# Permuted list places, one list scatter a step, and normed rows of 4,160 bytes

### What is the reference?

```python
# 10,000 nodes, 10,000 edges, 1,024 features, float32
h = layernorm(x) @ W
e = exp(-leaky_relu(al[src] + ar[dst], 0.1))
h_prime = segment_sum(e[:, None] * h[dst], src) / (segment_sum(e, src)[:, None] + 1e-5)
x = x + elu(h_prime)
y = layernorm(x)
scores = softmax(y @ gate_w + gate_b)
weights, indices = top_k(scores, 2)                # 8 experts, 2 a node
shared = mean of 2 shared SwiGLU experts (hidden 64)
x = x + shared + sum(weights * chosen two of 8 SwiGLU experts)
```

### Which lines change?

Four things change together. Places within a block of 128 list entries are permuted, so that places that follow one another lie 64 bytes apart. The four list scatters of a group are issued one in each of four steps (GpSimd's sequence of a step: gather, power, count, list). Rows of `normed` become 1,040 floats (4,160 bytes), and the weights and numbers are stored as 16 floats (64 bytes) instead of 4 a row. `ids` shares the storage of `in_class`, and the loop bounds move for the two more steps of the tail.

```diff
-ROUTE_STEPS = 28
+ROUTE_STEPS = 31
+LINES = 8
+LINES_BITS = 3
+LINE_BITS = 4
-XR = D + 4
+XR = D + 16
-ROUTE_LOOP = (TL - 11) // 4
-ROUTE_FROM = 3
+ROUTE_LOOP = (TL - 13) // 4
+ROUTE_FROM = 5
...
-                chosen = tile(route, "chosen", [P, GROUP, 4])
+                chosen = tile(route, "chosen", [P, GROUP, XR - D])
+                place_i = tile(route, "place_i", [P, 3, GROUP], i32)
-                ids = tile(route, "ids", [P, P], i32)
+                ids = in_class[:, 0:2, :].rearrange("p i c -> p (i c)").bitcast(i32)
...
-            def write_list(g):
+            def copy_tokens(g):
                 wait(pool, S["list_written"], g * (16 * GROUP))
                 pool.sem_inc(S["copies_begun"], 1)
                 order.done(pool.tensor_copy(tok[:, 0:in_group(g)], tok_ids[:, bass.ds(g * GROUP, in_group(g))]))
                 order.wait()
-                pool.wait_ge(S["place_ready"], g + 1)
+
+            def write_list(g, i):
+                if i >= in_group(g):
+                    return
+                if i == 0:
+                    copy_tokens(g)
+                    pool.wait_ge(S["place_ready"], g + 1)
                 pool.sem_inc(S["gathers_begun"], 1)
-                for i in range(in_group(g)):
-                    pool.indirect_dma_start(
-                        out=listed, out_offset=bass.IndirectOffsetOnAxis(ap=place_idx[:, i:i + 1], axis=0),
-                        in_=tok[:, i:i + 1], in_offset=None, bounds_check=NC * CAP * P - 1, oob_is_err=False
-                        ).then_inc(S["list_written"], 16)
+                pool.indirect_dma_start(
+                    out=listed, out_offset=bass.IndirectOffsetOnAxis(ap=place_idx[:, i:i + 1], axis=0),
+                    in_=tok[:, i:i + 1], in_offset=None, bounds_check=NC * CAP * P - 1, oob_is_err=False
+                    ).then_inc(S["list_written"], 16)
...
-                if is_group(j, c, 5):
-                    write_list(j + (c - 5) // GROUP)
+                for i in range(GROUP):
+                    if is_group(j, c, 5 + i):
+                        write_list(j + (c - 5 - i) // GROUP, i)
...
                 order.done(dve.tensor_reduce(out=place_f[:, 0:n], in_=placed[:, 0:n, :], axis=AX, op=ALU.add))
                 order.wait()
+                order.done(dve.tensor_copy(place_i[:, 0, 0:n], place_f[:, 0:n]))
+                order.wait()
+                dve.tensor_scalar(out=place_i[:, 1, 0:n], in0=place_i[:, 0, 0:n], scalar1=LINES - 1,
+                                  scalar2=LINE_BITS, op0=ALU.bitwise_and, op1=ALU.logical_shift_left)
+                dve.tensor_scalar(out=place_i[:, 2, 0:n], in0=place_i[:, 0, 0:n], scalar1=LINES_BITS,
+                                  scalar2=P // LINES - 1, op0=ALU.logical_shift_right, op1=ALU.bitwise_and)
+                order.done(dve.tensor_scalar(out=place_i[:, 0, 0:n], in0=place_i[:, 0, 0:n], scalar1=-P,
+                                             scalar2=None, op0=ALU.bitwise_and))
+                order.wait()
+                order.done(dve.tensor_tensor(out=place_i[:, 1, 0:n], in0=place_i[:, 1, 0:n],
+                                             in1=place_i[:, 2, 0:n], op=ALU.bitwise_or))
+                order.wait()
                 wait(dve, S["list_written"], g * (16 * GROUP))
+                placing = dve.tensor_tensor(out=place_idx[:, 0:n], in0=place_i[:, 0, 0:n], in1=place_i[:, 1, 0:n],
+                                            op=ALU.bitwise_or)
...
+            order.done(dve.memset(chosen[:, :, :], 0.0))
...
-            for c in range(4 * ROUTE_LOOP + ROUTE_FROM, TL + 4):
+            for c in range(4 * ROUTE_LOOP + ROUTE_FROM, TL + 6):
```

More of the change, by code:

```diff
@@ L477, in _ @@
                          ).then_inc(S["second_loaded"], 16)
-            for c in range(TL, TL + 4):
+            for c in range(TL, TL + 6):
                 route_step(0, c)
@@ L1267, in put_in_list @@
                 order.wait()
+                order.done(dve.tensor_copy(place_i[:, 0, 0:n], place_f[:, 0:n]))
[10 more added lines that the diff above has]
+                order.wait()
                 wait(dve, S["list_written"], g * (16 * GROUP))
+                placing = dve.tensor_tensor(out=place_idx[:, 0:n], in0=place_i[:, 0, 0:n], in1=place_i[:, 1, 0:n],
+                                            op=ALU.bitwise_or)
                 if n < GROUP:
[L1270 to L1274, removed]
+                    order.done(placing)
+                    order.wait()
+                    placing = dve.tensor_tensor(out=place_idx[:, n - 1:n], in0=place_idx[:, n - 1:n],
+                                                in1=beyond[:, :], op=ALU.add)
+                placing.then_inc(S["place_ready"], 1)
             def route_step(j, c):
```

### What did one profiled run look like?

One profiled execution on the slowest core, in us unless ns is written; L12 is line 12 of the kernel. 1 busy time (PEld: TensorE's weight loads), 2 busy tenths in 40 slices (PEclk: granted clock), 3 DMA queues, 4 the chain that ended last, 5 costly groups with the idle time before them and its releaser, 6 DMA issues.

```text
span 2689.9 us, 51044 instructions
## 1 busy us (share of the span) xinstructions
PE 2354.8 (88%) x14017; PEld 2071.3 (77%) x14018; DVE 1801.3 (67%) x5348; ACT 1101.6 (41%) x1696; POOL 1161.3 (43%) x1329
## 2 busy tenths in 40 slices
PE   3999999999999999367777777867669999999997
PEld 3888888888888888366666666766569999999996
DVE  8666666666666665266767776767647777777775
ACT  3222223222223222265656665656324444444443
POOL 5555555545555554223333323323324444444443
PEclk9999999999999999678889898889879999999998
DMA  5444445555555555578888888878644577677540
GB/s 186 128 133 133 137 136 143 149 144 151 152 150 149 150 149 134 138 246 180 207 180 185 206 197 180 196 183 192 167 77 82 122 158 161 145 163 149 106 76 5
DMA packets 182985, 405.19 MB, mean 151 GB/s; under 512 B 74410, under 2 KB 89454, under 8 KB 182634
## 3 DMA queue, kind: packets, MB, share of 16 engines
q0 software_dynamic: 83248, 206.89, 33.3%
q1 hardware_dynamic: 99706, 197.94, 28.3%
HBM read 249.76 MB, written 227.80 MB: 178 GB/s over the span
## 4 chain that ended last, share of the span: by engine, by line
PE 69%; DMA 12%; issue 9%; DVE 5%; POOL 3%; ACT 1%; POOLq 0%; SPq 0%; DVEq 0%; ACTq 0%
PE hp L1466 32%; PE pu L1624 10%; DMA acc_t<-acc,where_t 9%; PE agg L1484 5%; PE pu L1626 4%; PE tp L1612 3%; PE dp L1650 2%; PE tg L1651 2%; PE tg L1650 2%; PE dp L1651 2%; POOL listed L642 2%; PE dp L1566 1%; DVE x L1154 1%; PE tp L1530 1%; DMA listed<-tok,place_idx 1%
## 5 line engine op out<-in xcount | busy, mean ns | idle before, releaser
L1466 PE MATMUL hp<-w_hi,aggT_hi 128*128 128x512 f32 x1264 | 404.6, 401 | 0.0
L1624 PE MATMUL pu<-up_hl,x_hi 128*128 x1680 | 401.5, 336 | 0.6 <-DVE h_t L1412 0.6
L1466 PE MATMUL hp<-w_hi,aggT_lo 128*128 128x512 f32 x1264 | 397.4, 396 | 0.0
L1466 PE MATMUL hp<-w_lo,aggT_hi 128*128 128x512 f32 x1264 | 397.3, 396 | 0.0
L1626 PE MATMUL pu<-up_hl,x_lo 128*128 x1680 | 374.1, 223 | 0.0
L1626 PEld LDWEIGHTS pu<-up_hl,x_lo 128*128 128x128 f32 x1680 | 322.8, 192 | 0.0
L1624 PEld LDWEIGHTS pu<-up_hl,x_hi 128*128 128x128 f32 x1680 | 317.2, 189 | 1.1 <-issue 1.1
L602 POOL DMA_INDIRECT acc_t<-acc,where_t x79 | 88.7, 1123 | 476.1 <-DVE minus_mean L1163 378.2
L741 POOL DMA_INDIRECT out<-sum_t,put x105 | 168.1, 1601 | 281.7 <-DVE w_two L1389 198.8
L1466 PEld LDWEIGHTS hp<-w_lo,aggT_hi 128*128 128x128 f32 x1264 | 237.8, 188 | 57.7
L1466 PEld LDWEIGHTS hp<-w_hi,aggT_lo 128*128 128x128 f32 x1264 | 237.6, 188 | 57.3
(11 more groups left out here) (225 smaller groups left out, 5566.9 us busy)
## 6 DMA issues: line engine op xcount, KB each, us to landing
acc<-result SPq DMA_DIRECT2D x79, 520.0 KB, 5.1
x_in<-in_x SPq DMA_DIRECT2D x79, 512.0 KB, 3.5
normed<-xn SPq DMA_DIRECT2D x78, 512.0 KB, 3.2
out<-z_t SPq DMA_DIRECT2D x78, 512.0 KB, 6.0
up_raw<-in_up SPq DMA_DIRECT2D x38, 136.0 KB, 4.8
src_keys<-in_keys SPq DMA_DIRECT2D x79, 64.0 KB, 2.9
w_raw<-in_w SPq DMA_DIRECT2D x8, 512.0 KB, 9.8
second_d<-first SPq DMA_DIRECT2D x1, 4096.0 KB, 13.1
```

The costliest lines, as they stand in the source:

```text
L1466: mm = pe.matmul(out_ap[:, c0:c1], left, right[:, c0:c1], start=s, stop=e)
L1624: pe.matmul(to, x_hi[:, u, d, :], own, start=d == 0 and i == 0, stop=False, skip_group_check=True)
```

### What were the times without the change?

| what | value |
|---|---|
| time, median of 3 | 2714.71 us |
| the profiled execution's own time / its span | 2691.64 / 2689.9 us |
| busy, share of the span: PE, DVE, ACT, POOL | 88%, 67%, 41%, 43% |
| routing stage, 1500 to 1600 us: PE busy, DVE busy | 72.4 and 69.8 of 100 us |
| the same stretch: granted PE clock, DMA share, rate | 0.95, 0.89, 190 GB/s |
| list scatters `listed<-tok,place_idx` (L642) | 79, from 1217.7 to 1945.8 us |
| longest wait in the routing stage, by the waits from 1300 to 1900 us | POOL acc_t L602 <- DVE minus_mean L1163, 293.7 us in 39 waits |

### Faster or slower?

Faster: a run takes 6.2% less time than it did.

The kernel takes 2546.85 us (median of 4 runs, 2540.54 to 2547.89); beside it the kernel before took 2713.03 us. The ratio is 0.9381 (95% interval 0.9359 to 0.9402): 6.2% faster. In the profiled executions the routing stage ends, at the fetch of the lists, at 1815.2 us instead of 1960.4, 145 us earlier, and the span is 144.0 us shorter (2545.9 for 2689.9). The stages before and after the routing kept their lengths. The medians differ by more than these two traces, because the profiled execution of the kernel before (2691.64 us) was 23 us quicker than the median of its runs, and that of the changed kernel was not; no trace shows where those 23 us lie.

A forecast was written before the change was run, and what follows sets the result against it. The prediction took the routing stage's chain to be held by gathers waiting behind four list scatters, and then by the DMA share of 0.89. Sum: 2715 - 119 - 12 + 5 = 2589 us, range 2530 to 2655.

The forecast's parts named there:

- The burst of four scatters costs about 162 us in the stage: Routing stage: groups with four back-to-back list scatters take about 40 us instead of 30.5, about 17 times, 162 us in all.
- One scatter, a quarter of the burst, should mostly fit ahead of a gather: Routing stage: one scatter, about a quarter of 8 us, mostly fits the gather's 9 us; gain 7 x 17 = 119 us.
- The forecast's own way to the other side: Routing stage: every gather late behind its scatter, steps about 10.6 us instead of 10.0, kernel 2755 us; chance of slower 0.05.
- Spreading the places may shorten the scatter: Routing stage: placing list entries over 64-byte pieces may shorten the scatter itself; no size given, none in the sum.
- A DMA share of 0.89 allows no more than 33 us a group: Routing stage: the same bytes in fewer microseconds at DMA share 0.89, so about 33 us a group, not 30.5.
- The end of the stage gives 12 us: End of routing stage: last scatters wait on one issued steps earlier; most of the exposed 12.46 us goes, 12 us gained.
- VectorE's new instructions cost up to 15 us, of which 5 count: Routing stage: four small extra VectorE instructions a group, about 0.2 us each, perhaps 15 us over 20 groups, 5 counted.
- Wider rows change nothing in the expert stage: Expert stage: wider rows have no effect, because the chain there is TensorE's.

### Why was the prediction right on the outcome and wrong on the cause?

The forecast was 2589 us in a range of 2530 to 2655; measured were 2546.85 us, 42 us below it. The main cause of the gain is the permutation of the places: alone it took the kernel from 2723.99 to 2588.64 us, 135 us or 4.9%. Without it, list scatters of 128 four-byte writes held up the DMA engines for other traffic too, and the gather behind the scatters landed 11 to 17 us after its issue in each group of four steps. That the measured time fell into the range is luck: the mechanism that carried the forecast, one scatter a step, gives 2679.44 us alone, which lies outside the range.

- *The burst of four scatters costs about 162 us in the stage.* About right: the 78 steps got 140.5 us shorter (772.7 to 632.2 us), 39.6 us a group became 32.4, and the waits for the gather left the chain.
- *One scatter, a quarter of the burst, should mostly fit ahead of a gather, so issuing one a step brings the gain.* This step failed. With one scatter a step alone the kernel took 45 us less instead of the 119 us given to it. The waits behind a single scatter were 11.2 and 14.9 us in two steps of the chain, and the median landing of a gather rose from 5.0 to 9.2 us, where a gather has about 8 us. Dividing the burst's delay by four treated the scatter as a queue entry with a length of its own; it disturbs the other transfers too. With one scatter a step the stores of normalized rows, on another queue, landed after 10.6 us in the median, and after 3.6 us once the places were permuted. The forecast's own way to the other side (every gather late, 10.6 us a step, 2755 us) so had its condition right for unpermuted places. Its price was too high: the steps took 9.7 us on average in that kernel.
- *Spreading the places may shorten the scatter; no row prices that.* It was left out of the sum and was the main term: 135 us alone, and 141 us on top of one scatter a step (2679.44 to 2538.46). Of the forecast's reason nothing stays but its share in the pair: one scatter a step on top of the permutation brings another 50 us (2588.64 to 2538.46), because a short scatter does fit: no wait for a gather is left among the longest pieces of that kernel's chain.
- *A DMA share of 0.89 allows no more than 33 us a group.* This failed as well, and the 33 does not follow: 0.89 of a group of 40 us is 35.6 us. The groups came to 32.4 us on average, with VectorE's new work in them, and to 31.5 us where no scatter was in the way. From 1300 to 1700 us the share stayed at 0.85 and 0.84 while the rate rose from 192 to 240 GB/s. The share counted engines held up by the scatters. The floor met was VectorE's, 90% busy.
- *The end of the stage gives 12 us.* From the last gather's issue to the fetch of the lists it was 64.3 us before and is 60.3 us after: 4 us.
- *VectorE's new instructions cost up to 15 us, of which 5 count.* The integer work lengthens the step that finds the places from 7.62 to 8.26 us, 13 us over 20 groups, and all of it lies on the chain, since VectorE became the bound. The whole was sized about right; the share that counts was not.
- *Wider rows change nothing in the expert stage.* Right: it takes 729.5 us before and 730.7 after. What was missed is that they cost time in the routing stage: alone they made the kernel 1.9% slower (2774.34 for 2723.99 us), and the changed kernel without them took 2538.46 us, 8.4 us less. With them alone the waits behind the scatters average 18.6 us, beside 14.3 in the trace of the kernel before. Part of that gap is not theirs: that trace is of an execution of 2691.64 us, and the 50 us by which they slow the kernel come to about 2.6 us in each of 19 groups (an estimate). Why they lengthen the waits was not tried; the pitch, the larger small stores and the changed place of the lists in HBM all come with them.

So the miss of 42 us has two parts. The traces show 18 us: the steps gave 140.5 us where the sum has 119 less 5, and the end gave 4 where it has 12. The other 24 us no trace shows: the forecast took its terms from an execution of 2691.64 us and subtracted them from the median of 2714.71.

The Trainium skill, "DMA: Bandwidth & Descriptors", section Specifications, gives 512 bytes as the least transfer for line rate and a read-modify-write below it. It says nothing of the distance between small writes, and no run here shows whether a read-modify-write takes place. In these runs size alone does not set the cost: the same 4-byte writes, 64 instead of 4 bytes apart, made the kernel 4.9% faster.

The same page of the Trainium skill, section "Issuing engines are not separate DMA queues", says that transfers issued by different engines run on the same 16 DMA engines and interleave. The traces agree: beside one scatter a step issued by GpSimd, the stores issued by SyncE landed after 10.6 us with list neighbours 4 bytes apart, and after 3.6 us with 64.

What makes near writes slow stays open. One account is that a scatter lasts as long as the deepest pile of writes into one small piece of memory. With four scatters back to back, the waits for the gather exceed those at 64 bytes by 4.7 us with neighbours 4 bytes apart, 1.6 us at 8 and 0.2 us at 16. Piles of at most four, two and one in pieces of 16 bytes would give 4.7, 1.6 and 0. Pieces of 64 bytes would give 2.2 us at 8 bytes and 0.9 us at 16. That counts full piles; a scatter's 128 numbers go to 28 lists, 4.6 a list on average, so full piles of 16 should be rare. Which piece it is was not settled, because the runs at 8 and 16 bytes and those at 64 bytes were taken on different chips, beside which the kernel before itself took 2693.12 and 2723.99 us, and the trace at 4 bytes is of an execution of 2691.64 us.

### What carries over to other kernels?

When small scattered writes stand ahead of a transfer that the chain waits for, look at the rate in the slices around them: a hole of 8 to 34 GB/s with large stores in flight says that the writes hold up other transfers too, and then moving them in time helps little (45 us here); spreading their addresses (16 bytes between neighbours was enough here) helps most (135 us). A high DMA busy share at a low rate is not a bandwidth limit: the engines were 100% busy at 196 GB/s with unpermuted scatters, and 84% busy at 240 GB/s with permuted ones. Time each part of a bundled change alone: of three here, the permuted places were worth 4.9%, one scatter a step 1.6%, and the wide rows cost 1.9%.

### What did the runs show of the hardware that was not expected?

- 4-byte writes to HBM are slow by their distance: with four scatters of 128 back to back, the wait behind them averages 14.3, 11.2, 9.8 and 9.6 us at 4, 8, 16 and 64 bytes between neighbours.
- Four scatters of 512 bytes each left the 16 DMA engines at 8 to 34 GB/s for 5 and then 3 microseconds, while another queue had transfers of 512 KB in flight. After single scatters the rate fell to 12 to 49 GB/s.
- Storing whole 64 bytes at a pitch of 4,160 bytes, instead of 16 bytes at 4,112, did not speed up the small store: with four scatters back to back it took 3.3 us to land either way, and with one permuted scatter a step 3.8 us either way. Alone, the wide rows made the kernel 50 us slower.
- The kernel before took 2689 to 2724 us in the medians of four sets of runs; the three kernels with spread and permuted scatters on narrow rows, bounded by VectorE, took 2538.1 to 2538.5 us in two of these sets, on two chips.
